# Retention output and routing in one block: tile table in four parts, groupnorm spread over steps, shared units pipelined over more banks

## What was changed

Groupnorm of `o` is cut into measuring, variance, inversion and centring, each for chosen tiles at chosen steps. In a step of VectorE the woven piece stands ahead of ranking and of the slots. The cast of `entries` moves from step 4 to step 7. In the tail the gate pieces of units 3, 5 and 7 write banks 0 and 1, those of 2, 4 and 6 banks 5 and 6, all down pieces banks 3 and 7; `hT` has two buffers; the down pieces of a unit come behind the gate pieces of the next. The tile table is made in four parts, one behind the down pieces of each of the units 3, 4, 5 and 6. The first of the last four transposes goes to bank 4.

```diff
@@ -551,7 +551,8 @@
         self.gate_up = pg.sb(ctx, f"s{layer}_gate_up", [P, KC, 2 * self.width])
         self.down = pg.sb(ctx, f"s{layer}_down", [P, self.n, D])
         self.silu = pg.sb(ctx, f"s{layer}_silu", [P, 2, UNIT])
-        self.hT = pg.sb(ctx, f"s{layer}_hT", [P, self.n, UNIT])
+        hT = pg.sb(ctx, f"s{layer}_hT", [P, (1, 2)[layer], self.n, UNIT])
+        self.hT = hT
         self.weights_in = pg.sem(f"s{layer}_weights_in")
         self.gated = pg.sem(f"s{layer}_gated")
...
+    def hT_of(self, u):
+
+        return self.hT[:, u % 2 if self.layer else 0]
+
     def banks(self, u):
 
         if self.layer == 0:
             return (5, 6), (7, 6)
-        return ((5, 5), (5, 5)) if u < self.lean else ((5, 6), (5, 6))
+        return ((5, 5), (5, 5)) if u < self.lean else (((5, 0)[u % 2], (6, 1)[u % 2]), (3, 7))
 
     def tensor(self, pe, u, piece, xT, xT_in, arrived):
 
         nc, bank, n = self.nc, self.pg.bank, self.n
         gate_bank, down_bank = self.banks(u)
-        lean = u < self.lean
+        lean = self.layer == 1 and u < self.lean
...
                 if self.layer and u:
-                    pe.wait_ge(self.summed, 2 * u + 1 if u <= self.lean else 2 * u)
+                    if u <= self.lean:
+                        pe.wait_ge(self.summed, 2 * u + 1)
+                    else:
+                        pe.wait_ge(self.multiplied, (u - 1) * n)
             elif c == 1 and lean:
                 pe.wait_ge(self.multiplied, u * n + 1)
+            elif c == 1 and self.layer:
+                if u > self.lean:
+                    pe.wait_ge(self.multiplied, (u - 1) * n)
...
+            if self.layer and not lean and u > self.lean:
+                pe.wait_ge(self.summed, 2 * u + t)
             for c, (o, w) in enumerate(self.parts):
-                last = nc.tensor.matmul(bank[down_bank[t]][:], self.hT[0:w, c, t * P:(t + 1) * P], self.down[0:w, c, :],
...
             act.wait_ge(self.gated, u * self.n + piece + 1)
+            if self.layer and u:
+                act.wait_ge(self.multiplied, (u - 1) * self.n + piece + 1)
...
-            if piece == 0:
+            if piece == 0 and self.layer == 0:
                 v.wait_ge(self.downed, 2 * u + 1)
-            nc.vector.tensor_tensor(self.hT[0:w, piece, :], self.silu[0:w, piece % 2, :],
+            elif piece == 0 and u >= 2:
+                v.wait_ge(self.downed, 2 * u - 1)
...
-        LAST_TURNS = (0, 1, 3, 7)
+        tiles_ready = pg.sem("r1_tiles_ready")
+
+        LAST_TURNS = (4, 0, 1, 7)
...
-                    if n in (0, 2, 6):
-                        root_o((0, 2, 6).index(n) + 1)
-                g = WOVEN * PIECES
-                piece(g - 1)
+                    if n in (0, 3, 7):
+                        root_o((0, 3, 7).index(n) + 1)
...
+                gate_piece(WOVEN, 0)
+                gate_piece(WOVEN, 1)
                 for i in range(TB):
                     copy_xT(NT - TB + i, LAST_TURNS[i])
-                piece(g + 2)
                 take_logits(B - 1)
-                for g in range(g + 3, UNITS * PIECES):
-                    piece(g)
+                for u in range(WOVEN + 1, UNITS):
+                    gate_piece(u, 0)
+                    gate_piece(u, 1)
...
+                def place_tiles(part):
...
+                    if part == 0:
+                        v.wait_ge(counted, 1)
...
+                    if part == 1:
+                        link(nc.vector.tensor_tensor(after[:], start.unsqueeze(2).to_broadcast([P, N_TILES1, E]), all_ends,
+                                                     ALU.is_ge))
+                        link(nc.vector.tensor_reduce(te[:], after[:], AX.X, ALU.add))
+                    if part == 2:
+                        link(nc.vector.tensor_tensor(after[:], after[:], all_ends, ALU.mult))
+                        link(nc.vector.tensor_reduce(begin[:], after[:], AX.X, ALU.max))
+                    if part == 3:
+                        for i in range(2):
...
+                        nc.vector.tensor_copy(pg.tile_expert[:], te[:])
+                        nc.vector.tensor_scalar(pg.tile_down[:], te[:], 1.0, None, ALU.add)
+                        nc.vector.tensor_copy(pg.tile_begin[:], begin[:]).then_inc(tiles_ready, 1)
...
-                measure_o(0)
-                centre_o(0)
+                measure_o(0, range(TB))
+                vary_o(0)
+                invert_o(0)
+                centre_o(range(TB))
                 weigh_y(0)
                 for n in range(NT):
                     b, i = divmod(n, TB)
@@ -2121,46 +2154,71 @@
                         weigh_y(n + 1)
                     if n + 3 < NT:
                         rest_xn(n + 3)
-                    if n in (0, 2, 6):
-                        measure_o((0, 2, 6).index(n) + 1)
-                    if n in (1, 3, 7):
-                        centre_o((1, 3, 7).index(n) + 1)
+                    if n > WOVEN * TB:
+                        piece(woven_piece(n - 1))
+                    if n == 0:
+                        measure_o(1, range(TB))
+                        vary_o(1)
+                    if n == 1:
+                        invert_o(1)
+                        centre_o(range(4, 6))
+                    if n == 2:
+                        centre_o(range(6, 8))
+                        measure_o(2, range(2))
+                    if n == 3:
+                        measure_o(2, range(2, TB))
+                        vary_o(2)
                     if n == 4:
+                        vary(0)
+                        invert_o(2)
+                        centre_o(range(8, 10))
+                    if n == 5:
+                        normalise(0)
+                    if n == 6:
+                        centre_o(range(10, 12))
+                        measure_o(3, range(2))
                         nc.vector.memset(before[:, TB, :], 0.0)
+                    if n == 7:
+                        measure_o(3, range(2, TB))
+                        vary_o(3)
                         for t in range(NT):
                             nc.vector.tensor_copy(entries[:, t, :, 0], pg.const[:, C_TOK + t:C_TOK + t + 1].to_broadcast([P, K]))
-                    if b >= 1 and i == 0:
+                    if n == 8:
+                        invert_o(3)
+                        centre_o(range(12, 13))
+                    if b >= 2 and i == 0:
                         vary(b - 1)
-                    if b >= 2 and i == 0:
                         rank_and_choose(b - 2)
-                    if b >= 1 and i == 1:
+                    if n == 9:
+                        centre_o(range(13, 14))
+                    if b >= 2 and i == 1:
                         normalise(b - 1)
+                    if n == 10:
+                        centre_o(range(14, 16))
                     if b >= 2 and i == 2:
                         slots_of(b - 2)
-                    if n > WOVEN * TB:
-                        piece(woven_piece(n - 1))
-                g = WOVEN * PIECES
                 add(NT - 1)
                 measure_x(NT - 1)
                 vary(B - 1)
-                piece(g - 1)
+                piece(WOVEN * PIECES - 1)
                 rank_and_choose(B - 2)
                 normalise(B - 1)
-                piece(g)
+                gate_piece(WOVEN, 0)
+                gate_piece(WOVEN, 1)
                 slots_of(B - 2)
-                piece(g + 1)
-                piece(g + 2)
+                down_pieces(WOVEN)
                 rank_and_choose(B - 1)
-                piece(g + 3)
-                piece(g + 4)
+                gate_piece(WOVEN + 1, 0)
                 weigh(B - 1)
-                piece(g + 5)
+                gate_piece(WOVEN + 1, 1)
                 weigh_places(B - 1)
                 find_slots(B - 1)
-                piece(g + 6)
-                place_tiles()
-                for g in range(g + 7, UNITS * PIECES):
-                    piece(g)
+                for u in range(WOVEN + 2, UNITS):
+                    gate_piece(u, 0)
+                    gate_piece(u, 1)
+                    down_pieces(u - 1)
+                    place_tiles(u - WOVEN - 2)
+                down_pieces(UNITS - 1)
...
+                    if to == 4:
+                        pe.wait_ge(scored, B - 1)
...
-                g = WOVEN * PIECES
-                piece(g)
+                gate_piece(WOVEN, 0)
                 place_batch(B - 2)
-                piece(g + 1)
+                gate_piece(WOVEN, 1)
                 for i in range(TB):
                     turn(NT - TB + i, LAST_TURNS[i])
-                piece(g + 2)
+                down_piece(WOVEN, 0)
                 for i in range(TB):
                     choose(NT - TB + i)
-                piece(g + 3)
-                piece(g + 4)
-                piece(g + 5)
+                down_piece(WOVEN, 1)
+                gate_piece(WOVEN + 1, 0)
+                gate_piece(WOVEN + 1, 1)
                 place_batch(B - 1)
```

(77 more changed lines are left out.)

## The computation

```python
    # retention output
    mu = O.mean(axis=-1, keepdims=True)
    var = O.var(axis=-1, keepdims=True)
    Y = (O - mu) / jnp.sqrt(var + GN_EPS) * gn_gamma + gn_beta
    W = jax.nn.relu(x @ wg_w)
    return W * Y @ wo_w
...
    # experts of layer 1: 16 experts of width 192, 4 for each token
    scores = jax.nn.sigmoid(x @ router_w.T)
    _, topk_idx = jax.lax.top_k(scores + e_bias[None, :], TOP_K)
...
    routed, _ = jax.lax.scan(step, jnp.zeros_like(x), (gate_up_proj, down_proj, combine.T))
    shared = jax.nn.silu(x @ shared_gate_w.T) * (x @ shared_up_w.T) @ shared_down_w.T
    return (routed + shared).reshape(orig_shape)
```

## The kernel as it stood

| what | before |
|---|---|
| time, median of 3 (lowest to highest) | 1610.96 us (1609.93 to 1611.17) |
| the profiled execution: time, span | 1607.51 us, 1605.3 us |
| busy PE, PEld | 1334.0 us (83%), 816.3 us (51%) |
| busy DVE, ACT, POOL | 517.4 us (32%), 390.2 us (24%), 644.3 us (40%) |
| instructions | 18911 |

### Profiler output for the unedited kernel

The page is one execution under the profiler, slowest core; times in us unless marked ns, Lnnn a source line. Parts: engine busy times, 40 slices in busy tenths (PEclk is TensorE's granted clock), DMA queues, the critical chain, the costliest instruction groups (busy, mean ns, idle before and its releaser), DMA issues. The chain is left out here.

```text
span 1605.3 us, 18911 instructions
## 1 busy us (share of the span) xinstructions
PE 1334.0 (83%) x5775; PEld 816.3 (51%) x5775; DVE 517.4 (32%) x1357; ACT 390.2 (24%) x669; POOL 644.3 (40%) x607
## 2 busy tenths in 40 slices
PE   0257999499999999986279989988768999999997
PEld 0136676255454554552244467765434555555553
DVE  7875774011111111110541198656301111111111
ACT  3641331011111111110342212221012333333332
POOL 4230477523333333332442064326213555555553
PEclk9677999799999999999599999998889999999999
DMA  9037420079999999993714011129157665555644
GB/s 366 25 138 293 154 80 8 28 273 372 355 369 376 367 366 369 364 366 103 288 66 170 16 48 66 54 76 245 48 144 142 96 107 99 96 101 93 113 72 59
DMA packets 92607, 279.87 MB, mean 174 GB/s; under 512 B 26956, under 2 KB 29516, under 8 KB 78432
## 3 DMA queue, kind: packets, MB, share of 16 engines
q1 hardware_dynamic: 62032, 224.46, 38.9%
q0 software_dynamic: 30496, 54.43, 18.1%
HBM read 228.37 MB, written 54.74 MB: 176 GB/s over the span
## 5 line engine op out<-in xcount | busy, mean ns | idle before, releaser
L1393 PE MATMUL bank<-e_gate_up,x_res 128*128 x632 | 219.5, 491 | 2.8 <-ACT x_res L1441 2.8
L1359 POOL DMA_INDIRECT out<-x_res,e_entries x79 | 124.3, 1574 | 179.0 <-ACT x_res L1453 104.2
L1168 PE MATMUL bank<-e_gate_up,e_xT 128*64 128x352 f32 x1024 | 159.9, 464 | 0.7 <-ACT e_xT L1210 0.7
L1415 PE MATMUL bank<-e_down,x_res 96*128 x316 | 150.9, 600 | 8.9 <-SPq L1335 7.1
L1393 PEld LDWEIGHTS bank<-e_gate_up,x_res 128*128 128x128 f32 x632 | 114.8, 192 | 67.8 <-issue 5.8
L1123 POOL DMA_INDIRECT total<-e_y,e_targets x64 | 91.8, 1435 | 138.3 <-ACT e_y L1219 128.5
L722 POOL DMA_INDIRECT list<-r_entries,r_slots x96 | 94.6, 986 | 88.8 <-DVE r_entries L945 60.8
L606 PE MATMUL bank<-s_down,s_hT 128*128 128x512 f32 (+2 forms) x256 | 122.7, 621 | 8.9 <-DVE s_hT L624 8.9
L1168 PEld LDWEIGHTS bank<-e_gate_up,e_xT 128*64 128x64 f32 x1024 | 83.5, 138 | 79.3 <-issue 41.8
L1345 POOL DMA_INDIRECT x_res<-rows,e_entries x79 | 82.4, 1043 | 76.8 <-DMA e_entries<-list 46.0
L1242 DVE TENSOR_TENSOR e_h<-e_silu,bank 128x352 f32<-128x352 f32 x32 | 16.7, 522 | 289.8 <-ACT e_silu L1214 289.8
(11 more groups left out here) (280 smaller groups left out, 1948.3 us busy)
## 6 DMA issues: line engine op xcount, KB each, us to landing
e_gate_up<-in_gate_up SPq DMA_DIRECT2D x64, 1408.0 KB, 10.2
e_down<-in_down SPq DMA_DIRECT2D x32, 1024.0 KB, 13.2
e_down_rest<-in_down_rest SPq DMA_DIRECT2D x32, 384.0 KB, 16.9
e_gate_up<-in_gate_up SPq DMA_DIRECT2D x16, 768.0 KB, 15.8
total<-xa_zeros SPq DMA_DIRECT2D x32, 256.0 KB, 3.0
rows<-r_normed SPq DMA_DIRECT2D x32, 256.0 KB, 3.2
e_down<-in_down SPq DMA_DIRECT2D x16, 384.0 KB, 15.8
x_res<-in_x SPq DMA_DIRECT2D x4, 1024.0 KB, 8.7
```

The costliest lines, as they stand in the source:

```text
L1168: last = nc.tensor.matmul(bank[half][r, 0:W], xT[:, k, r], gate_up[:, i, e, k, half * W:(half + 1) * W], start=(k == 0), stop=(k == KC - 1))
L1359: nc.gpsimd.indirect_dma_start(out=total, out_offset=bass.IndirectOffsetOnAxis(ap=entries[:, j, 0:1], axis=0), in_=y[j % 2], in_offset=Non ...
L1393: last = nc.tensor.matmul(bank[j % 2][:, 0:2 * W], xT[j % 2][:, k, :], gate_up[:, bass.ds(e * (KC * 2 * W) + k * 2 * W, 2 * W)], start=(k ...
L1415: last = nc.tensor.matmul(bank[6 + j % 2][:], hT[0:w, c, :], down[:, bass.ds(e * (NP * D) + c * D, D)], start=(c == 0), stop=(c == NP - 1))
```

## Measured

New time over old: 0.9758, so faster.

| | before | after |
|---|---|---|
| time, median (lowest to highest of 4 runs) | 1610.53 us (1609.93 to 1611.17) | 1570.67 us (1566.85 to 1577.90) |
| span of the profiled execution | 1605.3 us | 1570.5 us |
| busy PE, DVE | 1334.0, 517.4 us | 1324.3, 509.8 us |

The ratio is 0.9758, 95% interval 0.972 to 0.9796: 39.9 us less by the medians, 33 to 45 us by the interval. The two profiled executions differ by 34.8 us.

A forecast was written before the change was run, and what follows sets the result against it. TensorE sets the pace between the end of retention and the start of the last expert stage, except where VectorE holds it up. Gains of 5 + 6 + 4.8 + 12, about 28 us, give 1583 us, range 1574 to 1593.

The forecast's parts named there:

- the clock: Slow matmuls of TensorE beside its waits: about 2 us near 1047 us, 3 us at the tail's start, about 1.5 in unit 3.
- crowded step 7: The entries casts move into an already full step 7 of VectorE; a charge of about 1.5 us.
- Idle: TensorE's waits: 6.5 us in steps 1 to 7, 4.4 in steps 8 to 15, 1.8 and 13.1 in the tail.
- the start of the tail: hT ahead of the slots saves a 1.80 us wait; the stretch after it, run at 0.52, gives back 3 us.
- the hold in step 12: Near 1047 us TensorE idles 4.38 us for an addition behind ranking, then runs at clock 0.69, about 2 us.
- the table: In unit 3 it held TensorE 9.43 us, plus about 1.5 us of low clock; pipelining the tail hides it.
- the fourth part: At the tail's end, the last quarter of the tile table delays the last two additions: about 2.5 us later than before.
- The weave: Near 1047 us an addition moves ahead of ranking on VectorE; a gain of about 6 us.
- the spread: Groupnorm and casts, in single steps up to 990 us, fit under TensorE once distributed: about 6.5 us, less about 1.5.

## Afterwards

### Why the prediction was right and wrong

The prediction was 1583 us, with a range of 1574 to 1593; the measured 1570.67 us lies 3.3 us below it. Direction and mechanism were right: TensorE was held by work that stood ahead of its operands in VectorE's program, and the change moves it away. **The step that failed is the size of one term, the clock**: 6.5 us were counted for it, and the matmuls of the block became 12.6 us shorter. One smaller charge, of 1.5 us for a crowded step 7, was also wrong. Together they make most of the 8 us by which the block lost more than the forecast 28 us. The block's 35.8 us alone would have given about 1575 us, inside the range; what carried the median past its edge is the part named at the end of the next paragraph. Point by point, from the two traces and the runs:

**Main cause of the measured outcome.** TensorE waits less for what stands ahead of its operands in VectorE's program, and its clock is higher. Of 35.8 us that the block lost between its first gate product and the first list load of the expert stage, 25.3 us are idle of TensorE (34.3 us before, 9.0 us after), 12.6 us are the same matmuls at a higher granted clock (219.45 to 206.88 us busy), and 2.0 us were given back at the end. Each half alone shows it: with only the steps' new order on VectorE the block took 236.2 us, and with only the pipelined tail and the table in parts 236.7 us, against 258.0 before and 222.2 with both. The remaining 4 us between 35.8 and the 39.9 us by the medians lie within the interval, and no cause was shown for them; the stretch ahead of the block, which no run changed, took 919.9 to 925.0 us in the eight traces.

**Idle: right.** The waits in the rows of TensorE that it counted are about 26 us (6.5 in steps 1 to 7, 4.4 in steps 8 to 15, into which pieces of the shared expert are woven, 1.8 and 13.1 in the tail). Measured: 6.2 us in steps 1 to 7, 5.0 us in steps 8 to 15, 1.7 us at the start of the tail (from the last step to the gate products of unit 3), 14.0 us behind it, and 1.6 us more idle in step 0. The 6.5 us were read from windows (930 to 990 us) that hold 7.4 us of idle, of which about 1.1 us lie in step 0, and VectorE was busy for 19.65 us only in one of them (17.00 us from 970 to 990 us).

**Clock: half of it missed.** The prediction counted 2 us behind the hold in step 12 (a wait of 4.38 us for an addition that stood behind ranking), 3 us in the start of the tail and 1.5 us behind the table. Measured were 2.6 us in steps 8 to 15, 4.5 us in the start of the tail and 2.1 us in units 3 to 7. It counted none in the first steps, where the matmuls of steps 1 to 7 became 2.6 us shorter as the clock went from 0.97 to 1.00; the kernel before had shown 0.91 from 970 to 990 us. Another 0.8 us came in step 0, and these are not shown to be the change's: with the same code of step 0 its matmuls took 14.9 us in one kernel and 13.4 us in another. A hold can cost its own length and the slow matmuls behind it. In the kernel before, 16 gate products took, behind a wait of 1.36 us, behind the hold in step 12, and in front of the table:

```profile
1012.48 3.67 PE L595 MATMUL bank<-xnT,s_gate_up 128*96 128x256 f32 x16 [1.36 <-DVE s_hT L624]
...
1047.01 5.91 PE L595 MATMUL bank<-xnT,s_gate_up 128*96 128x256 f32 x16 [4.38 <-issue]
...
1117.14 3.62 PE L595 MATMUL bank<-xnT,s_gate_up 128*96 128x256 f32 x16
```

Behind the table's 9.43 us they took 5.29 us. Busy TensorE less what the same products take undisturbed belongs in the sum for every hold whose rows show it, not for the largest alone. Four down products took 1.96 us at the full clock and 3.76 us at the low one. The Trainium skill, "TensorE: Matmul & The Clock Gate", section "What's actually happening", has a gate that passes every pulse or half of them by how busy TensorE was recently (2.4 or 1.2 GHz). The rows agree as to the two levels.

**Crowded step 7: the charge was wrong.** 1.5 us were charged because 16 small casts move into a step that was taken for full. In steps 1 to 7 TensorE was idle for 0.09 us in all. The DVE timelines of both kernels show the casts, in step 4 before and in step 7 after:

```profile
964.85 1.25 DVE L2131 CAST r_entries<-const 128x4 int32<-128x4 f32 x1
964.87 0.07 DVE L2129 MEMSET r_before<- 128x8 uint32 x1
966.01 4.45 DVE L2131 CAST r_entries<-const 128x4 int32<-128x4 f32 x15
```

```profile
985.00 1.23 DVE L2185 CAST r_entries<-const 128x4 int32<-128x4 f32 x16
```

The same 16 casts took 5.6 us where GpSimd was scaling tiles without a pause (958.57 to 970.09 us) and 1.23 us where GpSimd was idle (its last such instruction ended at 982.23 us). So their place was worth 4.4 us of VectorE, and step 7 was not overfull. The other six kernels repeat both: 5.6 us wherever the casts stood in step 4, 1.23 us wherever in step 7. That GpSimd is the reason is an inference from the overlap; it was not run by itself. The two small instructions named below, lengthened in the same way, support it. The Trainium skill, "SBUF — State Buffer", section "Who interferes with whom", says that casts, where their operands allow it, can take a port pair that VectorE shares with GpSimd, and then one blocks the other. The traces of both kernels agree in that the casts were slow under GpSimd's work and quick without it; they do not show the ports.

**The table: right, with a correction.** The prediction let the pipelining hide the table's 9.43 us. It does, and the cut into four parts does it alone as well. With the table cut and nothing pipelined, the idle of units 3 to 7 fell from 13.96 to 4.53 us; with it whole in the pipelined tail it was zero. The charge of 2.5 us for the fourth part, which delays the last additions, measured 2.0 us; the table ended 1.4 us behind the last product, and one addition more than before (0.6 us) follows it; with the table whole it vanished (4.27 us from the last product to the first list load, 6.28 us with four parts).

**The weave and the spread depend on each other.** The prediction priced them as two separate gains, of 5 and 6 us. With the woven piece moved ahead of ranking alone, the block fell by 13.5 us, 8.4 us in steps 8 to 15 and 5.5 us in the start of the tail. With groupnorm spread alone it fell by 8.2 us: 8.8 us won in steps 1 to 7, 5.9 us lost in steps 8 to 15, where the operand of the woven product came late (a wait of 3.87 us, 1.36 us before), and the rest won by the clock in the start of the tail. Of the 2.5 us more in that wait, the centring that moved there is 0.5 us; 2.1 us are two instructions on 128x4 elements behind it, which took 1.27 and 1.12 us in place of 0.16 and 0.17 us, while GpSimd scaled the tile just centred (1000.43 to 1003.06 us). With both moves together the steps had no such wait, so here the spread was harmless because the woven piece moved ahead at the same time.

**Left open.** What decides the clock in the start of the tail. It was 0.75 before, 0.76 with the table in parts alone, 0.90 in the changed kernel, 0.95 with only the tail changed, 0.97 with only the woven piece moved ahead, and 1.00 with only the steps changed and with groupnorm spread alone. The wait of 1.7 to 1.8 us ahead of its down product does not decide it alone (there in two runs at 1.00), nor the hold in step 12 (there in one of them). Each of these clocks comes from one trace, and a clock can differ between kernels whose code is the same up to there: in step 0 it was 0.81 in the kernel before and 0.89 with the table in parts alone. Those 6 us came through either half of the change, once.

### What to carry to other kernels

Where VectorE runs its program in order, put what TensorE waits for ahead of everything that only has to be ready some steps later, and do that before spreading other work: the spread alone cost 5.9 us in the steps that it moved work into, the moved statement alone gained 8.4 us there. Count a hold with the slow matmuls behind it, where the rows show them: here the clock gave back half as much again as the idle, though why it rose in one stretch stays open. Once the products of later units stand ready behind a long VectorE job, cutting that job brings nothing more, and its last part can delay the end (2.0 us here).

### What the runs showed of the hardware

- The same 16 casts of 128x4 elements took 5.6 us under continuous GpSimd work and 1.23 us without it, in four kernels each.
- Two instructions on 128x4 elements took 1.27 and 1.12 us while GpSimd scaled a tile, and 0.16 and 0.17 us in the kernel before, where GpSimd was idle.
- Two kernels with the same instructions in the start of the tail, and the same wait of 1.7 to 1.8 us in it, ran it at clocks of 0.76 and 1.00 (24.3 and 18.7 us): the clock of a stretch was not set by its own instructions and waits alone. It also differed where all the code up to there was the same (step 0: 0.81 and 0.89, 17.7 and 16.1 us).
